# Window attention after a group norm, on eight cores: the softmax denominator and a normalisation change engines, and TensorE's loop gets other waits and branches

## The chip, the cores and the metric

The kernel runs on all 8 cores of one Trainium2 chip. Each core takes one of the 8 images and shares nothing with the others. The metric is device time in microseconds (us) of the slowest core. Before the change the median of three runs is 644.82 us (642.74 to 644.97). Times inside an execution come from one profiled execution, on its slowest core; they count from that core's first instruction.

## The reference, cut to what matters

```python
def _gn(v, G=32, eps=1e-5):              # group norm, 4 channels to a group, no scale and no bias
    g = v.reshape(B_, G, C_ // G, H_, W_)
    ...
    return ((g - m) / jnp.sqrt(s + eps)).reshape(v.shape)

# x: (8, 128, 224, 224); windows of 7 x 7 pixels, 4 heads of 32 channels
qkv = jnp.einsum('bcxy,oc->boxy', xw, w_qkv)                      # xw: one window each
scores = jnp.einsum('bnhd,bmhd->bnmh', q, k) * scale
attn = jax.nn.softmax(scores, axis=-1)                            # axis -1 is the head
out = jnp.einsum('bnmh,bmhd->bnhd', attn, v)
out = jnp.einsum('bchw,oc->bohw', out, w_proj)
x = x + out                                                       # what is returned
```

The softmax runs over the four heads of one pair of pixels, not over the keys. Its maximum and its denominator are therefore taken over four planes of equal shape, one for each head.

## The kernel before

Channels lie on the 128 partitions. A core's image is 50,176 pixels in window order; it is read in strips of 1568 pixels that stay in SBUF, and the results are stored from the same place. While the strips arrive, VectorE takes their mean and variance. Then the scales of the group norm are folded into the weights of queries and keys, and the main part begins: 64 units of 16 windows (784 pixels), and within a unit two octets of 8 windows (392 pixels).

The main part is a software pipeline written out by hand. In step t every engine does one piece of work for each stage, and the stages belong to different units; `steps([(stage, offset), ...])` writes the list, and an offset of -2 means that step t works on unit t-2. GpSimd, VectorE, ScalarE and SyncE have all 64 steps written out. TensorE runs a loop of two steps to a turn, and it runs it twice: first one turn on zeros while the strips are still being loaded, then the real 32 turns (`Fori` over `round_`). Because the first real steps lack some stages, `If` on the turn number leaves those out.

The stages of step t, in the order in which an engine's queue holds them:

- TensorE (`step`): `first_k`, `first_q` (octet 0 of unit t, three passes each for 32-bit accuracy), `project_second(t-5)`, `second_q`, `second_k` (octet 1), `attend(t-4)` (values times attention into `ps_out`), `scores(t)` (into `ps_scores`), `first_v`, `second_v` (unit t-2), `project_first(t-4)` (output weights, again into `ps_out`).
- ScalarE: copies keys and queries out of PSUM as they come, `normalise(t-2)` (writes `xn`, the input of the values), `copy_attended(t-4)` (`att_out_high`), `next_high_part(t+2)` (`xn_high`), `exp(t-1)`, and the two copies of the values of unit t-2.
- VectorE: the two residual additions of unit t-5 (they read `ps_out`), `reciprocal(t-2)`, `low_of_attended(t-4)` (`att_out_low`, reads `ps_out` and `att_out_high`), `max_of_heads(t)` and `subtract_max(t)` (both read `ps_scores`).
- GpSimd: `sum_halves(t-2)` and `sum_heads(t-2)` (the denominator), `next_low_part(t+1)` (`xn_low`), `normalise_attention(t-3)` (`att`, the exponentials times the reciprocal).

Each engine's queue runs in order, and waits on semaphores tie the queues together. Four of them matter below. `attend` waits until both residual additions of the unit before it are done (`s_res`), since these read the bank it overwrites. `copy_attended` waits for `attend`. `low_of_attended` waits for `copy_attended` (`s_oh`), and stands ahead of `max_of_heads` in VectorE's queue. `scores` waits for the last keys and queries and until `subtract_max` has emptied `ps_scores` (`s_free`). On TensorE a wait is an instruction of its own that also takes the count back (`wait_ge(...).then_inc(..., -1)`).

Of the kernel before, what the change touches and what calls it, by code (L numbers as in the profile page):

```python
# [17 lines left out]
def window_attention_groupnorm_kernel(nc, x, w_qkv_t, w_proj_t, group_mean, out):  # L18
# [43 lines left out]
    with ctx:  # L62
# [45 lines left out]
        half = sb("half", [P, 2, PN])  # L108
        den = sb("den", [P, 2, PN])
        rden = sb("rden", [P, 2, PN])  # L110
# [40 lines left out]
        s_half = sem("half_sums_ready")  # L151
        s_den = sem("denominator_ready")
        s_r = sem("reciprocal_ready")
# [7 lines left out]
        s_k_copied = [sem(f"octet{o}_k_copied") for o in range(2)]  # L161
        s_q_copied = [sem(f"octet{o}_q_copied") for o in range(2)]
# [28 lines left out]
        def unit_tokens(u):  # L191
            return xn[:, u % 2, :, 0:N]
# [67 lines left out]
        def _(pool):  # L260
# [37 lines left out]
            def sum_halves(u):  # L298
                a = expd[:, u % EXPS, :, :]
                pool.wait_ge(s_e, u + 1)  # L300

                need(pool, s_den, u)
                pool.tensor_tensor(half[:, :, :], a[:, 0:2, :], a[:, 2:4, :],  # L303
                                   ALU.add).then_inc(s_half, 1)

            def sum_heads(u):
                pool.wait_ge(s_half, u + 1)

                need(pool, s_r, u - 1)
                pool.tensor_tensor(den[:, u % 2, :], half[:, 0, :], half[:, 1, :],  # L310
                                   ALU.add).then_inc(s_den, 1)

            def normalise_attention(u):
# [4 lines left out]
                                   rden[:, u % 2, :].unsqueeze(1).broadcast_to([P, NH, PN]),  # L318
# [6 lines left out]
            steps([(sum_halves, -2), (sum_heads, -2), (next_low_part, 1), (normalise_attention, -3)])  # L325
            normalise_attention(NUNIT - 3)
            sum_halves(NUNIT - 2)
            sum_heads(NUNIT - 2)
            sum_halves(NUNIT - 1)
            sum_heads(NUNIT - 1)  # L330
# [3 lines left out]
        def _(act):  # L334
# [9 lines left out]

            act.wait_ge(s_w, 48)
# [43 lines left out]
            def copy_first_k(u):  # L389
                copy_k(u, 0, ps_even, s_k_copied[0])  # L390

            def copy_first_q(u):
                copy_q(u, 0, ps_odd, s_q_copied[0])

            def copy_second_q(u):
                copy_q(u, 1, ps_even, s_q_copied[1])
# [7 lines left out]
            def copy_second_k(u):  # L404
                copy_k(u, 1, ps_odd, s_k_copied[1])

            def exp(u):
                a = expd[:, u % EXPS, :, :]
                act.wait_ge(s_sub, u + 1)
                act.activation(a, a, ACT.Exp, scale=-SCALE).then_inc(s_e, 1)  # L410

            def copy_attended(u):
# [10 lines left out]
                   (normalise, -2), (copy_attended, -4), (next_high_part, 2), (exp, -1),  # L423
                   (copy_first_v, -2), (copy_second_v, -2)], NUNIT - 1)
            copy_first_k(NUNIT - 1)
            copy_first_q(NUNIT - 1)
            copy_second_q(NUNIT - 1)
            copy_second_k(NUNIT - 1)
            normalise(NUNIT - 3)
            copy_attended(NUNIT - 5)  # L430
            exp(NUNIT - 2)
            copy_first_v(NUNIT - 3)
            normalise(NUNIT - 2)
            copy_second_v(NUNIT - 3)
            exp(NUNIT - 1)
            copy_attended(NUNIT - 4)
            normalise(NUNIT - 1)
            copy_first_v(NUNIT - 2)
            copy_second_v(NUNIT - 2)
# [372 lines left out]
```

## Time and profile before

| | |
|---|---|
| median of three runs | 644.82 us |
| span of the profiled execution, first to last instruction | 641.1 us (the eight cores: 639.0 to 641.1) |
| busy share of the span: TensorE matmul, weight load | 89%, 82% |
| VectorE, GpSimd, ScalarE | 90%, 84%, 72% |
| granted TensorE clock, mean of the span | 0.965 |
| moved by DMA | 64.85 MB, mean 101 GB/s |

The profiled execution has no time of its own beside its span; the runs take 1.6 to 3.9 us more than 641.1, which is the part around the first and last instruction. The profile has three parts. To about 80 us the strips are loaded, and TensorE runs its first turn on zeros. From about 95 to 127 us the pipeline fills. From 127 us, the first `attend`, to 615 us, the last one inside the loop, it runs evenly, 59 steps in all; the last 26 us empty it. In rows below, "x128" behind a matmul group is the count of records: one `attend` is 64 matmuls of the program and 128 records.

### The profile page before, as it was taken

The page shows a single profiled execution, that of the slowest core. Times are in us where ns is not written, and L with a number is a line of the kernel's source. Part 1 is how long each engine was busy: PE and PEld are TensorE (multiplying, and loading weights), DVE is VectorE, ACT ScalarE, POOL GpSimd, SP SyncE. Part 2 cuts the span into 40 slices and gives each one's busy share as a digit, 9 for nine tenths or more (in the row PEclk, how much of TensorE's full clock was granted, in tenths as well). Part 3 has the DMA queues.
Part 4 walks back from the last instruction along what each step waited for, and adds up shares of the span by engine and source line. Part 5 has one row for each costly group of instructions (what it writes and reads, how often), then busy time and mean ns, then how long its engine had stood idle before and what let it go on. Part 6 is the DMA issues. An engine that isn't in the chain of part 4 may idle for free. (4 is left out here: it accounts for less than half of the span.)

```text
span 641.1 us, 42151 instructions; the slowest of 8 cores (639.0 to 641.1 us)
## 1 busy us (share of the span) xinstructions
PE 569.9 (89%) x19201; PEld 523.9 (82%) x19201; DVE 576.0 (90%) x524; ACT 459.5 (72%) x643; POOL 537.3 (84%) x277
## 2 busy tenths in 40 slices
PE   0863177899999999999999999999999999999997
PEld 0563146899999999999999999999999999999985
DVE  2877874899999999999999999999999999999986
ACT  0001005888888888888888888888888888888883
POOL 9002003899999999999999999999999999999993
PEclk9976677999999999999999999999999999999999
DMA  8999920001333333333333333311111111000013
GB/s 236 330 324 322 326 90 1 1 1 50 100 101 100 100 101 101 100 101 101 100 100 101 101 100 101 100 51 51 51 50 50 51 50 50 37 39 38 38 75 128
DMA packets 13276, 64.85 MB, mean 101 GB/s; under 512 B 1472, under 2 KB 3392, under 8 KB 13248
## 3 DMA queue, kind: packets, MB, share of 16 engines
q1 hardware_dynamic: 13248, 64.56, 31.2%
q14 instruction: 21, 0.17, 0.1%
q8 instruction: 7, 0.11, 0.1%
HBM read 38.86 MB, written 25.69 MB: 101 GB/s over the span
## 5 line engine op out<-in xcount | busy, mean ns | idle before, releaser
L317 POOL TENSOR_TENSOR att<-expd,rden 128x1568 f32<-128x1568 f32 x63 | 223.0, 3540 | 0.0
L735 DVE RECIPROCAL rden<-den 128x392 f32<-128x392 f32 x64 | 166.6, 2603 | 12.1 <-POOL den L310 5.5
L283 POOL TENSOR_TENSOR xn_low<-pixels,xn_high 128x784 fp32r<-128x784 f32 x64 | 119.0, 1860 | 42.5 <-ACT xn_high L343 42.5
L303 POOL TENSOR_TENSOR half<-expd 128x784 f32<-128x784 f32 x64 | 120.9, 1889 | 8.9 <-ACT expd L410 8.7
L529 PE MATMUL ps_scores<-queries,keys 32*64 32x49 f32 x8448 | 103.7, 232 | 22.7 <-issue 10.8
L720 DVE TENSOR_REDUCE smax<-ps_scores 128x392 f32<-128x1568 f32 x64 | 113.8, 1778 | 10.8 <-PE ps_scores L529 10.8
L529 PEld LDWEIGHTS ps_scores<-queries,keys 32*64 32x64 f32 x8448 | 96.9, 133 | 31.1 <-issue 31.1
L727 DVE TENSOR_TENSOR expd<-smax,ps_scores 128x1568 f32<-128x1568 f32 x64 | 114.4, 1787 | 2.2
L539 PEld LDWEIGHTS ps_out<-att,values 49*32 49x32 f32 x7936 | 78.6, 105 | 23.9 <-issue 23.9
L410 ACT ACTIVATE expd<-expd 128x1568 f32<-128x1568 f32 x64 | 96.2, 1503 | 0.8 <-DVE expd L727 0.8
L539 PE MATMUL ps_out<-att,values 49*32 49x49 f32 x7936 | 85.6, 213 | 5.8 <-issue 4.3
L666 DVE BATCH_NORM_STATS2 bn<-pixels 128x6 f32<-128x392 f32 x128 | 62.6, 555 | 24.3 <-DMA pixels<-x 24.0
L343 ACT ACTIVATE xn_high<-pixels 128x784 fp32r<-128x784 f32 x64 | 54.1, 847 | 38.4 <-DMA pixels<-x 38.4
L485 PE MATMUL ps_even<-w_qkv,xn 128*128 128x128 f32 x528 | 77.8, 291 | 0.1
L740 DVE TENSOR_TENSOR pixels<-ps_out,pixels 128x392 f32<-128x392 f32 x124 | 64.4, 561 | 9.3 <-DVE expd L727 0.5
L485 PE MATMUL ps_odd<-w_qkv,xn 128*128 128x128 f32 x528 | 71.3, 279 | 0.0
L310 POOL TENSOR_TENSOR den<-half 128x392 f32<-128x392 f32 x64 | 66.0, 1031 | 5.0
L485 PEld LDWEIGHTS ps_even<-w_qkv,xn 128*128 128x128 f32 x528 | 65.6, 195 | 4.1 <-issue 0.2
L364 ACT ACTIVATE xn<-pixels,coef 128x784 f32<-128x784 f32 x64 | 67.0, 1048 | 0.0
L485 PEld LDWEIGHTS ps_odd<-w_qkv,xn 128*128 128x128 f32 x528 | 65.9, 196 | 0.0
L378 ACT ACTIVATE keys<-ps_even,bias 128x392 f32<-128x392 f32 x64 | 37.7, 589 | 36.4 <-PE ps_even L480 36.4
L371 ACT ACTIVATE queries<-ps_even,bias 128x392 f32<-128x392 f32 x64 | 37.6, 588 | 30.8 <-PE ps_even L480 30.7
(81 smaller groups left out, 975.0 us busy)
## 6 DMA issues: line engine op xcount, KB each, us to landing
pixels<-x SPq DMA_DIRECT2D x47, 784.0 KB, 19.5
out<-pixels SPq DMA_DIRECT2D x30, 784.0 KB, 5.0
out<-pixels SPq DMA_DIRECT2D x8, 196.0 KB, 2.1
pixels<-x SPq DMA_DIRECT2D x4, 196.0 KB, 21.2
w_qkv<-w_qkv_t SPq DMA_DIRECT2D x1, 192.0 KB, 8.7
w_proj<-w_proj_t SPq DMA_DIRECT2D x1, 64.0 KB, 8.7
group<-group_mean SPq DMA_DIRECT2D x1, 64.0 KB, 8.9
```

What stands on the lines that cost most here:

```text
L283: pool.tensor_tensor(xn_low[:, u % RING, :], unit_pixels(u), plain(xn_high[:, u % RING, :]), ALU.subtract).then_inc(s_low, 1)
L303: pool.tensor_tensor(half[:, :, :], a[:, 0:2, :], a[:, 2:4, :], ALU.add).then_inc(s_half, 1)
L310: pool.tensor_tensor(den[:, u % 2, :], half[:, 0, :], half[:, 1, :], ALU.add).then_inc(s_den, 1)
L317: pool.tensor_tensor(att[:, u % RING, :, :], expd[:, u % EXPS, :, :], rden[:, u % 2, :].unsqueeze(1).broadcast_to([P, NH, PN]), ALU.mult). ...
L364: act.activation(unit_tokens(u), by_window(unit_pixels(u)), ACT.Identity, scale=coef[:, 0:1], bias=coef[:, 1:2]).then_inc(s_xn, 1)
L410: act.activation(a, a, ACT.Exp, scale=-SCALE).then_inc(s_e, 1)
L485: mm = pe.matmul(ps[:, a * C:(a + 1) * C], xn[:, u % 2, w:w + 2, :].rearrange("p j n -> p (j n)"), w_qkv[:, 2 * C:3 * C], start=True, stop ...
L529: mm = pe.matmul(ps_s[j * HALF:(j + 1) * HALF, h, a * N:(a + 1) * N], keys[rows, u % RING, t:t + HALF], queries[rows, u % RING, t:t + N], ...
L539: mm = pe.matmul(banks[h * HD:(h + 1) * HD, j, a * N:(a + 1) * N], values[rows, u % RING, a, h * HD:(h + 1) * HD], att[rows, u % RING, h, ...
L720: dve.tensor_reduce(smax[:, :], ps_s[:, :, 0:PN].rearrange("p h n -> p n h"), AX.X, ALU.max).then_inc(s_max, 1)
L727: dve.tensor_tensor(expd[:, u % EXPS, :, :], smax[:, :].unsqueeze(1).broadcast_to([P, NH, PN]), ps_s[:, :, 0:PN], ALU.subtract).then_inc(s ...
L735: dve.reciprocal(rden[:, u % 2, :], den[:, u % 2, :]).then_inc(s_r, 1)
```

## The change

The reciprocal of the denominator is no longer taken on VectorE: ScalarE takes the logarithm of the denominator (`log_of_denominator`) and then the exponential of its negative (`reciprocal`). The denominator itself, on GpSimd in two additions before, is one reduction over the heads on VectorE (`sum_of_heads`). GpSimd, without these additions, takes over `normalise` from ScalarE. ScalarE does `next_high_part` ahead of `copy_attended`. On TensorE the counts of octet 1's queries and keys become one semaphore (`s_second`), the waits on `s_free` and `s_xn` move ahead of `attend`, and one `If` covers `attend`, `scores`, the values and the projection, with an `Else` that holds a second copy of the last three for the first turns. In ScalarE's program the table set that has both functions is loaded once, at its start.

```diff
-        rden = sb("rden", [P, 2, PN])
+        rden = sb("rden", [P, EXPS, PN])
...
 (GpSimd)
-            def sum_halves(u):
-                a = expd[:, u % EXPS, :, :]
-                pool.wait_ge(s_e, u + 1)
-                need(pool, s_den, u)
-                pool.tensor_tensor(half[:, :, :], a[:, 0:2, :], a[:, 2:4, :],
-                                   ALU.add).then_inc(s_half, 1)
-
-            def sum_heads(u):
-                pool.wait_ge(s_half, u + 1)
-                need(pool, s_r, u - 1)
-                pool.tensor_tensor(den[:, u % 2, :], half[:, 0, :], half[:, 1, :],
-                                   ALU.add).then_inc(s_den, 1)
+            def normalise(u):
+                pool.wait_ge(s_v_ps, 2 * (LEAD + u - RING + 1))
+                pool.tensor_scalar(unit_tokens(u), by_window(unit_pixels(u)), coef[:, 0:1], coef[:, 1:2],
+                                   ALU.mult, ALU.add).then_inc(s_xn, 1)
...
-            steps([(sum_halves, -2), (sum_heads, -2), (next_low_part, 1), (normalise_attention, -3)])
+            steps([(normalise_attention, -3), (normalise, -1), (next_low_part, 2)])
...
 (ScalarE)
+            act.preload_act_table_set("natural_log_exp_and_others")
...
-            def normalise(u):
-                loaded(u)
-                act.wait_ge(s_v_ps, 2 * (LEAD + u - RING + 1))
-                act.activation(unit_tokens(u), by_window(unit_pixels(u)), ACT.Identity,
-                               scale=coef[:, 0:1], bias=coef[:, 1:2]).then_inc(s_xn, 1)
...
+            def log_of_denominator(u):
+                act.wait_ge(s_den, u + 1)
+                act.activation(den[:, u % 2, :], den[:, u % 2, :], ACT.Ln).then_inc(s_ln, 1)
+
+            def reciprocal(u):
+                act.wait_ge(s_ln, u + 1)
+                need(act, s_o_ps, LEAD + u - EXPS + 1 if u >= EXPS else 0)
+                act.activation(rden[:, u % EXPS, :], den[:, u % 2, :], ACT.Exp,
+                               scale=-1.0).then_inc(s_r, 1)
...
             steps([(copy_first_k, 0), (copy_first_q, 0), (copy_second_q, 0), (copy_second_k, 0),
-                   (normalise, -2), (copy_attended, -4), (next_high_part, 2), (exp, -1),
-                   (copy_first_v, -2), (copy_second_v, -2)], NUNIT - 1)
+                   (next_high_part, 2), (copy_attended, -4), (exp, -1), (log_of_denominator, -2),
+                   (copy_first_v, -2), (copy_second_v, -2), (reciprocal, -2)])
...
 (TensorE)
             def first_v(u):
-                pe.wait_ge(s_xn, 1).then_inc(s_xn, -1)
                 project_v(u, 0, ps_even).then_inc(s_v_ps, 1)
...
             def scores(u):
-                pe.wait_ge(s_q_copied[1], 1).then_inc(s_q_copied[1], -1)
-                pe.wait_ge(s_k_copied[1], 1).then_inc(s_k_copied[1], -1)
-                pe.wait_ge(s_free, 1).then_inc(s_free, -1)
+                pe.wait_ge(s_second, 2).then_inc(s_second, -2)
...
                 second_q(t)
                 second_k(t)
+                pe.wait_ge(s_free, 1).then_inc(s_free, -1)
+                pe.wait_ge(s_xn, 1).then_inc(s_xn, -1)
                 with pe.If(turn >= ATTEND_FROM):
                     attend(t - 4)
-                scores(t)
-                with pe.If(turn >= VALUES_FROM):
+                    scores(t)
                     first_v(t - 2)
                     second_v(t - 2)
                     project_first(t - 4)
+                with pe.Else():
+                    scores(t)
+                    with pe.If(turn >= VALUES_FROM):
+                        first_v(t - 2)
+                        second_v(t - 2)
+                        project_first(t - 4)
...
 (VectorE)
-                need(dve, s_den, u - EXPS + 3)
+                need(dve, s_o_ps, LEAD + u - EXPS + 1 if u >= EXPS else 0)
                 dve.tensor_tensor(expd[:, u % EXPS, :, :],
...
-            def reciprocal(u):
-                dve.wait_ge(s_den, u + 1)
-                dve.reciprocal(rden[:, u % 2, :], den[:, u % 2, :]).then_inc(s_r, 1)
+            def sum_of_heads(u):
+                dve.wait_ge(s_e, u + 1)
+                need(dve, s_r, u - 1)
+                dve.tensor_reduce(den[:, u % 2, :], expd[:, u % EXPS, :, :].rearrange("p h n -> p n h"), AX.X,
+                                  ALU.add).then_inc(s_den, 1)
...
-            steps([(add_first_residual, -5), (add_second_residual, -5), (reciprocal, -2),
+            steps([(add_first_residual, -5), (add_second_residual, -5), (sum_of_heads, -2),
                    (low_of_attended, -4), (max_of_heads, 0), (subtract_max, 0)])
```

The last units, which are written out behind the lists, are changed to match.

TensorE's program, from the second pass over queries and keys in the first step of a turn, before; names in brackets are the semaphores an instruction waits for (`octet1_q_copied` and `octet1_k_copied` are the copies of octet 1, `scores_used` is `s_free`, `unit_normalised` is `s_xn`):

```order
28 L479 MATMUL ps_odd<-xn_low,w_high 128x392
29 L480 MATMUL ps_odd<-xn_high,w_low 128x392
30 L575 COMPARE_AND_BRANCH
31 L539 MATMUL ps_out<-att,values 32x49 [waits attention_ready,octet_residual_added]
32 L539 MATMUL ps_out<-att,values 32x49 x63
33 L575 UNCONDITIONAL_BRANCH
34 L529 MATMUL ps_scores<-queries,keys 64x49 [waits octet1_q_copied,octet1_k_copied,scores_used]
35 L529 MATMUL ps_scores<-queries,keys 64x49 x63
36 L578 COMPARE_AND_BRANCH
37 L485 MATMUL ps_even<-w_qkv,xn 128x128 [waits unit_normalised]
```

The same place in the changed program:

```order
28 L465 MATMUL ps_odd<-xn_low,w_high 128x392
29 L466 MATMUL ps_odd<-xn_high,w_low 128x392
30 L560 COMPARE_AND_BRANCH [waits scores_used,unit_normalised]
31 L522 MATMUL ps_out<-att,values 32x49 [waits attention_ready,octet_residual_added]
32 L522 MATMUL ps_out<-att,values 32x49 x63
33 L512 MATMUL ps_scores<-queries,keys 64x49 [waits octet1_q_and_k_copied]
34 L512 MATMUL ps_scores<-queries,keys 64x49 x63
35 L471 MATMUL ps_even<-w_qkv,xn 128x128 x4
```

Between the matmuls of `attend` and those of `scores` stood a branch and three waits; one wait is left. Between `scores` and the values stood a branch and a wait; nothing is left. Two waits have moved to the place ahead of `attend`.

ScalarE's program of one step, from the copy of octet 1's keys to the copy of the next unit's first keys, before:

```order
57 L378 ACTIVATE keys<-ps_odd,bias 128x392
58 L364 ACTIVATE xn<-pixels,coef 128x16x49
59 L418 ACTIVATE att_out_high<-ps_out 128x2x8x49
60 L343 ACTIVATE xn_high<-pixels 128x784
61 L410 ACTIVATE expd<-expd 128x1568
62 L385 ACTIVATE values<-ps_even 128x512
63 L385 ACTIVATE values<-ps_odd 128x512
64 L378 ACTIVATE keys<-ps_even,bias 128x392
```

The same step in the changed program:

```order
61 L360 ACTIVATE keys<-ps_odd,bias 128x392
62 L331 ACTIVATE xn_high<-pixels 128x784
63 L411 ACTIVATE att_out_high<-ps_out 128x2x8x49
64 L392 ACTIVATE expd<-expd 128x1568
65 L396 ACTIVATE den<-den 128x392
66 L367 ACTIVATE values<-ps_even 128x512
67 L367 ACTIVATE values<-ps_odd 128x512
68 L402 ACTIVATE rden<-den 128x392
69 L360 ACTIVATE keys<-ps_even,bias 128x392
```

The normalisation (`xn`) has left the place ahead of `att_out_high`, and `xn_high` has moved into it. The logarithm stands between `exp` and the first copy of the values, the second exponential between the second copy of the values and the next keys.

## Rows read from the trace of the kernel before

**Rows 1.** Busy us by engine, first to last attend of the loop.
```profile
core 2: us, PE busy (x) PEld busy (x) DVE busy (x) ACT busy (x) POOL busy (x), PEclk, DMA share, GB/s
127.16:615.17 488.01, 478.62 (x17111) 451.41 (x17111) 469.26 (x354) 420.33 (x591) 483.39 (x237) 1.00 0.23 74
```

**Rows 2.** Timeline of TensorE: the first attend and what precedes it, the last one.
```profile
start us, us, engine line op out<-in xcount [idle before <-releaser]
126.90 0.34 PE L480 MATMUL ps_odd<-xn_high,w_low 128*128 128x392 f32 x1
127.16 1.05 PE L539 MATMUL ps_out<-att,values 49*32 49x49 f32 x92
...
615.17 1.37 PE L539 MATMUL ps_out<-att,values 49*32 49x49 f32 x128
```

**Rows 3.** Timeline of GpSimd, one even step.
```profile
307.99 1.03 POOL L310 TENSOR_TENSOR den<-half 128x392 f32<-128x392 f32 x1
308.98 1.86 POOL L283 TENSOR_TENSOR xn_low<-pixels,xn_high 128x784 fp32r<-128x784 f32 x1
310.80 3.54 POOL L317 TENSOR_TENSOR att<-expd,rden 128x1568 f32<-128x1568 f32 x1
314.29 1.89 POOL L303 TENSOR_TENSOR half<-expd 128x784 f32<-128x784 f32 x1
316.26 1.03 POOL L310 TENSOR_TENSOR den<-half 128x392 f32<-128x392 f32 x1
```

**Rows 4.** Timeline of VectorE, the same step.
```profile
309.05 2.60 DVE L735 RECIPROCAL rden<-den 128x392 f32<-128x392 f32 x1 [0.17 <-POOL den L310]
311.57 0.91 DVE L746 TENSOR_TENSOR att_out_low<-ps_out,att_out_high 128x784 fp32r<-128x784 f32 x1
312.40 1.78 DVE L720 TENSOR_REDUCE smax<-ps_scores 128x392 f32<-128x1568 f32 x1
314.21 1.79 DVE L727 TENSOR_TENSOR expd<-smax,ps_scores 128x1568 f32<-128x1568 f32 x1
316.15 1.04 DVE L740 TENSOR_TENSOR pixels<-ps_out,pixels 128x392 f32<-128x392 f32 x2
```

**Rows 5.** Timeline of TensorE, the same step.
```profile
309.03 1.38 PE L539 MATMUL ps_out<-att,values 49*32 49x49 f32 x128
310.54 1.54 PE L529 MATMUL ps_scores<-queries,keys 32*64 32x49 f32 x128
...
316.92 0.34 PE L480 MATMUL ps_odd<-xn_high,w_low 128*128 128x392 f32 x1
317.33 1.38 PE L539 MATMUL ps_out<-att,values 49*32 49x49 f32 x128
```

**Rows 6.** Timeline of ScalarE, the same step.
```profile
309.50 1.05 ACT L364 ACTIVATE xn<-pixels,coef 128x784 f32<-128x784 f32 x1
310.45 0.82 ACT L418 ACTIVATE att_out_high<-ps_out 128x784 fp32r<-128x784 f32 x1
...
313.31 0.59 ACT L385 ACTIVATE values<-ps_even 128x512 f32<-128x512 f32 x1
314.09 0.60 ACT L385 ACTIVATE values<-ps_odd 128x512 f32<-128x512 f32 x1 [0.19 <-PE ps_odd L485]
315.17 0.59 ACT L378 ACTIVATE keys<-ps_even,bias 128x392 f32<-128x392 f32 x1 [0.47 <-PE ps_even L480]
```

**Rows 7.** Groups by line: busy, mean ns; idle before, releaser.
```profile
L343 ACT ACTIVATE xn_high<-pixels 128x784 fp32r<-128x784 f32 x64 | 54.1, 847 | 38.4 <-DMA pixels<-x 38.4
L346 ACT ACTIVATE w_proj_high<-w_proj 128x128 fp32r<-128x128 f32 x1 | 0.3, 310 | 10.2 <-DMA group<-group_mean 10.2
L262 POOL MEMSET xn_high<- 128x1568 f32 x1 | 1.4, 1404 | 0.0
```

**Rows 8.** Timeline of TensorE in the tail, behind the loop.
```profile
632.22 1.38 PE L539 MATMUL ps_scores<-att,values 49*32 49x49 f32 x128 [0.22 <-PEq L633]
633.86 1.37 PE L539 MATMUL ps_scores<-att,values 49*32 49x49 f32 x128 [0.26 <-PEq L640]
635.16 1.58 PE L623 MATMUL ps_scores<-queries,w_proj 128*128 128x392 f32 x4
```

**Rows 9.** Timeline of TensorE in its first turn, on zeros.
```profile
34.76 0.46 PE L529 MATMUL ps_scores<-queries,keys 32*64 32x49 f32 x26
40.46 1.78 PE L529 MATMUL ps_scores<-queries,keys 32*64 32x49 f32 x102 [5.25 <-issue]
```

**Rows 10.** Instruction queues: packets, MB, share; 30 to 65, 105 to 112, 127 to 615.
```profile
q8 instruction: 4, 0.07, 0.7%
...
q8 instruction: 1, 0.02, 1.1%
...
q1 hardware_dynamic: 6480, 36.13, 23.0%
q14 instruction: 18, 0.15, 0.1%
```

More of the change, by code:

```diff
@@ L160, in window_attention_groupnorm_kernel @@
         s_xn = sem("unit_normalised")
-        s_k_copied = [sem(f"octet{o}_k_copied") for o in range(2)]
-        s_q_copied = [sem(f"octet{o}_q_copied") for o in range(2)]
+        s_k_copied = sem("octet0_k_copied")
+        s_second = sem("octet1_q_and_k_copied")
+        s_q_copied = sem("octet0_q_copied")
         s_v_copied = [sem(f"octet{o}_v_copied") for o in range(2)]
@@ L323, in next_low_part @@
                     low_part(u)
-            steps([(sum_halves, -2), (sum_heads, -2), (next_low_part, 1), (normalise_attention, -3)])
+            steps([(normalise_attention, -3), (normalise, -1), (next_low_part, 2)])
             normalise_attention(NUNIT - 3)
[L327 to L330, printed above, removed]
+            normalise(NUNIT - 1)
             normalise_attention(NUNIT - 2)
@@ L389, in copy_first_k @@
             def copy_first_k(u):
[L390 removed]
+                copy_k(u, 0, ps_even, s_k_copied)
             def copy_first_q(u):
[L393 removed]
+                copy_q(u, 0, ps_odd, s_q_copied)
             def copy_second_q(u):
[L396 removed]
+                copy_q(u, 1, ps_even, s_second)
             def copy_first_v(u):
@@ L422, in _ @@
             steps([(copy_first_k, 0), (copy_first_q, 0), (copy_second_q, 0), (copy_second_k, 0),
-                   (normalise, -2), (copy_attended, -4), (next_high_part, 2), (exp, -1),
-                   (copy_first_v, -2), (copy_second_v, -2)], NUNIT - 1)
[L425 to L434, printed above, removed]
+                   (next_high_part, 2), (copy_attended, -4), (exp, -1), (log_of_denominator, -2),
+                   (copy_first_v, -2), (copy_second_v, -2), (reciprocal, -2)])
             exp(NUNIT - 1)
-            copy_attended(NUNIT - 4)
-            normalise(NUNIT - 1)
+            copy_attended(TAIL)
             copy_first_v(NUNIT - 2)
+            log_of_denominator(NUNIT - 2)
             copy_second_v(NUNIT - 2)
-            copy_attended(NUNIT - 3)
+            reciprocal(NUNIT - 2)
+            log_of_denominator(NUNIT - 1)
+            reciprocal(NUNIT - 1)
+            copy_attended(TAIL + 1)
             copy_first_v(NUNIT - 1)
@@ L591, in _ @@
             given(s_low, LEAD)
-            given(s_xn, LEAD)
-            given(s_k_copied[0], LEAD)
-            given(s_q_copied[0], LEAD)
-            given(s_q_copied[1], LEAD)
-            given(s_k_copied[1], LEAD)
+            given(s_xn, LEAD + 2)
+            given(s_k_copied, LEAD)
+            given(s_q_copied, LEAD)
+            given(s_second, 2 * LEAD)
             given(s_v_copied[0], LEAD + 3)
@@ L635, in _ @@
                 with pe.If(late < 1):
+                    copied(s_xn)
                     copied(s_v_copied[0])
@@ L643, in _ @@
                 with pe.If(late < 1):
+                    copied(s_xn)
                     copied(s_v_copied[0])
@@ L770, in _ @@
             dve.wait_ge(s_tail, 2).then_inc(s_res, 2)
-            reciprocal(NUNIT - 2)
-            reciprocal(NUNIT - 1)
+            sum_of_heads(NUNIT - 1)
+            normalise_last(NUNIT - 1)
             add_first_residual(TAIL)
```

16 lines of the change are left out of this document (7 added, 9 removed).

## The prediction

> **What bounds the kernel now.** I read the busy table of the even stretch first. Of its 488.01 us GpSimd is busy for 483.39, TensorE for 478.62, VectorE for 469.26 and ScalarE for 420.33, at a granted clock of 1.00 throughout [rows 1]. Three engines are nearly full, so the table alone names no bound; the timelines do. From the first attend at 127.16 to the last in the loop at 615.17 there are 59 steps [rows 2], hence (615.17 − 127.16) / 59 = 8.271 us for one. On GpSimd the four operations of a step follow one another with no gap that the trace shows, and the denominator's second addition comes back after 316.26 − 307.99 = 8.27 us [rows 3]. GpSimd's queue therefore sets the step. TensorE is close behind. If nothing but its own work counted, the next attend would start 0.26 us after the last second_k matmul, as the first attend did (127.16 − 126.90, [rows 2]); that one starts at 316.92, so the loop would take 316.92 + 0.26 − 309.03 = 8.15 us instead of the 8.30 of that step [rows 5].
>
> VectorE is the third. The denominator arrives from GpSimd at about 309.0, the reciprocal runs from 309.05 to 311.65 [rows 4], and low_of_attended stands behind it, although the copy that it also needs ended at 310.45 + 0.82 = 311.27 [rows 6]. So the reciprocal is on the path: GpSimd's denominator releases it, and it holds up low, maximum, subtraction and residuals, after which attend may start.
>
> **GpSimd's part of the change.** Both additions leave, 1.89 + 1.03 us, and the normalisation of 784 elements with scale and offset comes in. No such operation is in the trace. From below, the memset of 1568 elements took 1.404 us [rows 7], 0.70 for half as many; from above, an addition of two tensors gives 784 results in 1.89 [rows 3]. With one input it should lie nearer the lower one: I take 1.0. The two operations that stay have a pitch of 1.82 and 3.49 (308.98 to 310.80 to 314.29), so GpSimd needs 5.31 + 1.0 = 6.3 us a step, with ends of 6.0 and 7.2. All are below 8 us, so this edit costs nothing; it would bind only above 8.03 − 5.31 = 2.7. GpSimd will wait.
>
> **VectorE's part.** The reciprocal's 2.60 leaves and the sum over four heads, 1568 elements to 392, arrives. The maximum has the same shape and took 1.78 [rows 4]; I take that. The ends are 0.52 (one 392-wide addition, half of the pair's 1.04) and the reciprocal's 2.60. Its input, an exponential of the step before, is long there. It can start when the residuals end, 0.14 us ahead of attend, and ends at 309.05 + 1.78 = 310.83, ahead of the copy's end at 311.27. Up to 2.2 us it costs nothing, as low then waits for the copy.
>
> With this, the wait that takes the reciprocal's place is the chain attend → copy_attended → low → maximum → subtraction → residuals → attend. Its links by the rows of one step: attend to the start of the copy 310.45 − 309.03 = 1.42; copy 0.82; to low 0.03 (an estimate, the small gap between dependent instructions elsewhere in these rows); low to maximum 312.40 − 311.57 = 0.83; maximum to subtraction 1.81; to the residuals 1.94; residuals 1.04; to attend 317.33 − 317.19 = 0.14 [rows 4 to 6]. The sum is 8.03 us.
>
> **TensorE's part.** Between attend and scores a branch and two of three waits go. The distance in the loop is 310.54 − 309.03 = 1.51 [rows 5]; behind the loop, where one wait and no branch lies between an attend and the next matmuls, it is 635.16 − 633.86 = 1.30 [rows 8]. That is 0.21 less, and 8.15 − 0.21 = 7.94 for TensorE's own loop, a shade under the chain. The two waits that come ahead of attend have lower end zero: the sequencer handles them while the second_k matmuls run, and both events (subtraction at 316.00, xn far earlier) are past. Upper end: all of the 0.21 comes back there, 8.15. Zero is nearer, as TensorE's queue is full at that place, with matmuls 0.17 us apart. The branch and wait between scores and values may give another 0.1 that I do not count. In the first steps, where attend is skipped, nothing hides the waits, and the Else copy has to be read in: the ramp is between −0.8 (four steps of 0.21) and +5.25, the stop that one run of identical matmuls shows in the first turn, while an instruction packet was moved [rows 9, 10]. I take +1.
>
> **ScalarE's part.** normalise, 1.05, leaves. high takes its place in about 0.85 [rows 7], from 309.50 to 310.35, so copy_attended still starts when attend is done, at 310.45 [rows 6]. The logarithm and the second exponential work on 392 elements. Activations of 128 and 784 elements took 0.31 and 0.847 [rows 7]; between them 392 comes to 0.53, and these two are the ends. If one of them loads a table of functions each time, the cost is far above; the single set that the program loads at its start should spare that. The logarithm is done before the first copy of the values, which waits for TensorE. The second exponential falls into the 0.47 us before the keys' copy at 315.17, the second copy of the values ending at 314.69 [rows 6]. So 0.53 would move the keys by some 0.06 where the queue runs as before; but the values come 0.21 earlier relative to attend, and so leave it room. At 0.85 the keys, and the second pass over them, slip by about 0.2.
>
> **The sum.** 59 × (8.271 − 8.03) = 14.2 us less; ramp +1. In the tail 0.22 and 0.26 us of waits before two attends [rows 8] could go, and I count nothing. Together −13.2. The profiled execution's span is 641.1 us, of which 627.9 remain. The runs lie 1.6 to 3.9 above that span, the median 3.7: 644.8 − 13.2 = 631.6, stated as 631.5. The own range of this case is 7.9 to 8.13 us a step: 59 × 0.37 = 22 and 59 × 0.14 = 8 us less, so 623 to 637.
>
> **Rivals.**
>
> TensorE binds at 8.15, since the removed waits come back ahead of attend. For it: TensorE is the second fullest engine. Against it: the 1.30 of the tail. 59 × 0.12 = 7.1 us less, 637.
>
> The gain is eaten. The exponential on ScalarE takes 0.85 or more and delays the keys by some 0.2, and TensorE with them: 8.15 + 0.1 or so, 641.6 to 648. The 0.47 gap speaks for it, the room above against it.
>
> GpSimd stays the bound, with a normalisation above 2.96 us, or VectorE's sum takes more than the reciprocal: for each 0.1 us above 8.27, 5.9 us more; 648 to 670. Against it: the three rows that give 1.89 or less.
>
> Slower, by TensorE's program. Its loop gets a second copy of scores, values and one projection: 128 + 16 + 3 = 147 records a step. A turn of two steps has 2 × 17111 / 59 = 580 now [rows 1], and would have 874, which the branch over the Else has to jump across. If its instructions no longer stay loaded, each turn stops at least once. A stop took 5.25 us while the strips were arriving [rows 9]; with transfers at a share of 0.23 I take half, 2.6: 30 turns × 2.6 = 79 us, 710 us. The bounds are 0 and 158. It decides from one stop of 0.25 us per step on. Against it: from 127 to 615 us TensorE's instruction queue, q8, moves nothing at all [rows 10], so the loop of 580 records is held.
>
> On this the Trainium skill ("Runtime: NRT & Kernel Launch", Instruction fetch mechanics) says that a taken branch whose target is outside a window of two blocks of 256 instructions forces a fetch. By that rule the present loop would stop each turn as well, so the trace disagrees. The same section gives TensorE room for 2048 instructions; with a load for each matmul the 874 records would be some 1750, and the loop would still fit. By the one number the result is the 710 of this rival, by the other the forecast.
>
> **How the numbers follow.** The forecast has 0.57, TensorE at 8.15 0.13, the eaten gain 0.08, GpSimd or VectorE above the old step 0.08, the program's loading 0.14. A difference under 0.5%, 3.2 us, could not be told from no change here: faster is below 641.6, slower above 648.0. So faster 0.70, same 0.08, slower 0.22. The range 623 to 652 leaves out most of the last case and the far end of the one before it.
>
> **What would show it.** Steps of 8.03 us between attends; low_of_attended waiting for ScalarE's copy; GpSimd idle for some 1.7 us a step with a normalisation near 1.0; a sum near 1.78; attend to scores near 1.30; logarithm and exponential near 0.53, with no idle time on TensorE ahead of second_k; no packets of q8 in the loop. The forecast is wrong if a step is 8.15 or longer, if low waits for VectorE's own sum, or if matmuls of one run lie microseconds apart.

## The result, and the profile after

The changed kernel takes 1145.59 us (median of 4 runs, 1145.03 to 1149.98) against 644.89 for the one before: a ratio of 1.780, 95% interval 1.776 to 1.785. The prediction was 631.5, with 623 to 652 as its range. It had named what happened, as the last of its rivals, but with a chance of 0.14 and a price of 710 us.

Three rows of the page of the profile after: busy time of the engines (PE is TensorE, PEld its weight loads, DVE VectorE, ACT ScalarE, POOL GpSimd), the granted clock in 40 slices in tenths, and the queue of TensorE's instructions (packets, MB, share).

```profile
PE 733.9 (64%) x19201; PEld 660.5 (58%) x19201; DVE 613.2 (54%) x524; ACT 469.1 (41%) x707; POOL 419.6 (37%) x213
...
PEclk9767778777889877878878788887777777787779
...
q8 instruction: 291, 4.77, 2.1%
```

No engine is full any more; the fullest is busy for 64% of the span. q8 moved 7 packets before and moves 291 now, 4.77 / 291 = 0.016 MB each. [Rows 10] has the row of before that answers to it: nothing on q8 from 127 to 615 us. The timeline of TensorE, one turn of two steps (start, duration, what it is; in brackets the idle time before it and what ended it, "issue" being nothing that the profile shows, "PEq" TensorE's own sequencer):

```profile
601.44 1.19 PE L512 MATMUL ps_scores<-queries,keys 32*64 32x49 f32 x93
604.78 0.55 PE L512 MATMUL ps_scores<-queries,keys 32*64 32x49 f32 x35 [2.16 <-issue]
...
614.21 0.66 PE L464 MATMUL ps_even<-xn_high,w_high 128*128 128x392 f32 x1 [6.36 <-PEq L481]
614.67 0.53 PE L465 MATMUL ps_even<-xn_low,w_high 128*128 128x392 f32 x1
...
617.69 0.34 PE L466 MATMUL ps_even<-xn_high,w_low 128*128 128x392 f32 x1
...
619.81 0.46 PE L512 MATMUL ps_scores<-queries,keys 32*64 32x49 f32 x27
622.17 1.25 PE L512 MATMUL ps_scores<-queries,keys 32*64 32x49 f32 x101 [1.90 <-issue]
...
630.89 0.54 PE L464 MATMUL ps_even<-xn_high,w_high 128*128 128x392 f32 x1 [4.96 <-PEq L481]
```

There are two kinds of stop. One cuts the run of 128 matmuls of `scores` in two, after 93 records in one step and after 27 in the other: equal instructions without a wait between them, as in the first turn of the kernel before [rows 9]. The other, longer, stands before `first_k`, where TensorE has just jumped over the Else. Behind it matmuls take 0.53 us for some 3 us, then 0.34 again. The same turn by windows (length, busy time of each engine with records, granted clock, DMA share, GB/s), then its two pieces behind the stop, then the main part from its first attend to the last one in the loop, 59 steps as before the change:

```profile
core 0: us, PE busy (x) PEld busy (x) DVE busy (x) ACT busy (x) POOL busy (x), PEclk, DMA share, GB/s
601.44:636.61 35.17, 19.80 (x588) 18.21 (x581) 17.19 (x13) 14.57 (x23) 12.67 (x6) 0.85 0.17 50
614.20:617.30 3.10, 3.09 (x10) 3.10 (x11) 0.00 (x0) 1.17 (x2) 0.00 (x0) 0.50 0.02 5
617.30:620.30 3.00, 2.97 (x162) 2.52 (x160) 2.77 (x2) 2.23 (x4) 0.28 (x1) 0.99 0.02 5
146.02:1110.87 964.85, 633.53 (x17111) 579.98 (x17111) 499.93 (x354) 429.53 (x649) 373.46 (x177) 0.80 0.13 42
```

After a stop of 6 us the clock is granted at 0.50, its lower level of 1.2 GHz, and then at 0.99; before the change the main part had 1.00 [rows 1]. And the waits of TensorE over the same 964.85 us (total, times, longest):

```profile
PE ps_even L464 <- PEq L481: 222.9, 57, 6.4
PE ps_scores L512 <- issue: 108.5, 59, 2.4
```

So a step takes 964.85 / 59 = 16.35 us on average, and (222.9 + 108.5) / 59 = 5.62 us of it are stops. The groups of the operations that the change moved or added (busy time, mean ns of one; idle time before them and what ended it):

```profile
L308 POOL TENSOR_TENSOR att<-expd,rden 128x1568 f32<-128x1568 f32 x63 | 221.2, 3512 | 354.9 <-ACT rden L402 354.9
L727 DVE TENSOR_REDUCE den<-expd 128x392 f32<-128x1568 f32 x64 | 189.1, 2955 | 0.9 <-DVE expd L718 0.4 <-DVE pixels L733 0.2
L711 DVE TENSOR_REDUCE smax<-ps_scores 128x392 f32<-128x1568 f32 x64 | 114.6, 1791 | 131.4 <-PE ps_scores L512 131.4
...
L301 POOL TENSOR_SCALAR xn<-pixels,coef 128x784 f32<-128x784 f32 x64 | 64.7, 1012 | 0.0
...
L402 ACT ACTIVATE rden<-den 128x392 f32<-128x392 f32 x64 | 33.4, 522 | 0.0
L396 ACT ACTIVATE den<-den 128x392 f32<-128x392 f32 x64 | 33.3, 520 | 0.5 <-DVE den L727 0.5
```

The normalisation (1.012 us) and the two activations (0.52) came out as estimated. The sum over the heads did not: 2.955 us, where the maximum of the same shape takes 1.79. That is a second fault, hidden here behind the first.

### The profile page after: what moved, and what is told of

Its sections match the earlier page's. It is cut to its first block and busy times, and to the rows that moved or that the text cites. A ratio compares the mean times of both kernels' runs of the same rounds, so it can differ in the third digit from the quotient of the medians.

```text
span 1143.3 us, 42017 instructions; the slowest of 8 cores (1130.9 to 1143.3 us)
## 1 busy us (share of the span) xinstructions
PE 733.9 (64%) x19201; PEld 660.5 (58%) x19201; DVE 613.2 (54%) x524; ACT 469.1 (41%) x707; POOL 419.6 (37%) x213
## 3 DMA queue, kind: packets, MB, share of 16 engines
q8 instruction: 291, 4.77, 2.1%
## 5 line engine op out<-in xcount | busy, mean ns | idle before, releaser
L464 PE MATMUL ps_even<-xn_high,w_high 128*128 128x392 f32 x132 | 67.3, 510 | 229.3 <-PEq L481 228.2
L512 PE MATMUL ps_scores<-queries,keys 32*64 32x49 f32 x8448 | 124.8, 247 | 136.4 <-issue 125.9
L727 DVE TENSOR_REDUCE den<-expd 128x392 f32<-128x1568 f32 x64 | 189.1, 2955 | 0.9 <-DVE expd L718 0.4
L464 PEld LDWEIGHTS ps_even<-xn_high,w_high 128*128 128x128 f32 x132 | 35.1, 266 | 251.0 <-issue 250.8
L367 ACT ACTIVATE values<-ps_even 128x512 f32<-128x512 f32 x64 | 38.2, 597 | 163.0 <-PE ps_even L471 163.0
L471 PE MATMUL ps_even<-w_qkv,xn 128*128 128x128 f32 x528 | 103.0, 355 | 0.2
L471 PEld LDWEIGHTS ps_even<-w_qkv,xn 128*128 128x128 f32 x528 | 87.3, 250 | 5.3 <-issue 0.5
L471 PE MATMUL ps_odd<-w_qkv,xn 128*128 128x128 f32 x528 | 89.8, 327 | 0.0
L471 PEld LDWEIGHTS ps_odd<-w_qkv,xn 128*128 128x128 f32 x528 | 85.5, 245 | 0.0
L739 DVE TENSOR_TENSOR att_out_low<-ps_out,att_out_high 128x784 fp32r<-128x784 f32 x60 | 58.3, 972 | 23.6 <-ACT att_out_high L411 23.1
```

Of the source, the lines that this page charges most:

```text
L464: pe.matmul(ps[:, 0:TOK], w_high[:, w, :], high, start=True, stop=False)
L471: mm = pe.matmul(ps[:, a * C:(a + 1) * C], xn[:, u % 2, w:w + 2, :].rearrange("p j n -> p (j n)"), w_qkv[:, 2 * C:3 * C], start=True, stop ...
L512: mm = pe.matmul(ps_s[j * HALF:(j + 1) * HALF, h, a * N:(a + 1) * N], keys[rows, u % RING, t:t + HALF], queries[rows, u % RING, t:t + N], ...
L727: dve.tensor_reduce(den[:, u % 2, :], expd[:, u % EXPS, :, :].rearrange("p h n -> p n h"), AX.X, ALU.add).then_inc(s_den, 1)
```

## The experiments

### The program of TensorE's loop

Theory 1: TensorE's instructions no longer stay loaded, because of the second copy in the Else. Theory 2: the denominator's longer way over three engines makes TensorE wait, and the stops are those waits.

**e1_no_else** takes the Else away and leaves all else of the change.

```diff
                 with pe.If(turn >= ATTEND_FROM):
                     attend(t - 4)
-                    scores(t)
-                    first_v(t - 2); second_v(t - 2); project_first(t - 4)
-                with pe.Else():
-                    scores(t)
-                    with pe.If(turn >= VALUES_FROM): ...
+                scores(t)
+                with pe.If(turn >= VALUES_FROM):
+                    first_v(t - 2); second_v(t - 2); project_first(t - 4)
```

> The changed kernel without the Else: attend under one If, scores outside, values and projection under a second If, as before; all moves between engines and all other edits of the waits stay. Theory 1 (TensorE's longer loop no longer stays loaded): q8 falls from 291 packets to about 7, the stops of 2 to 6 us inside runs of matmuls go, and what is left is VectorE's queue with the sum at 2.95 us: 2.95 + 0.03 + 0.83 + 1.81 + 1.94 + 1.17 = 8.7 us a step, 59 x (8.7 - 8.27) = 27 us over before, about 670 us. Theory 2 (the longer way of the denominator over VectorE, ScalarE and GpSimd makes TensorE wait, and the stops are its wait): nothing or little changes, above 1000 us.

Measured: 654.16 us, ratio 1.0195 (1.0176 to 1.0213) to 641.77 for before on that chip; 7 packets on q8. 1145.59 − 654.16 = 491 us go with the Else, 654.16 − 641.77 = 12 stay. VectorE's timeline shows what they are:

```profile
311.22 2.97 DVE L722 TENSOR_REDUCE den<-expd 128x392 f32<-128x1568 f32 x1
314.09 0.98 DVE L734 TENSOR_TENSOR att_out_low<-ps_out,att_out_high 128x784 fp32r<-128x784 f32 x1
314.97 1.79 DVE L706 TENSOR_REDUCE smax<-ps_scores 128x392 f32<-128x1568 f32 x1
316.80 1.79 DVE L713 TENSOR_TENSOR expd<-smax,ps_scores 128x1568 f32<-128x1568 f32 x1
318.73 1.04 DVE L728 TENSOR_TENSOR pixels<-ps_out,pixels 128x392 f32<-128x392 f32 x2
319.69 2.97 DVE L722 TENSOR_REDUCE den<-expd 128x392 f32<-128x1568 f32 x1
```

No idle time stands in these rows: VectorE sets the step, 319.69 − 311.22 = 8.47 us, and 59 × (8.47 − 8.27) = 12 us. The expectation of 8.7 had taken durations for the sum and the residuals; by starts the sum takes 2.87 and the residuals 0.96, since an instruction begins about 0.1 us before the one ahead of it ends.

The main part of e1_no_else, from its own first to its last attend, for comparison with the 964.85 us above:

```profile
125.37:624.84 499.47, 474.90 (x17111) 449.55 (x17111) 488.30 (x355) 423.09 (x650) 376.37 (x177) 1.00 0.20 73
```

TensorE is busy for 474.90 / 59 = 8.05 us a step here, at a clock of 1.00, and for 633.53 / 59 = 10.74 with the Else, at 0.80. The Else thus costs 5.62 us in stops and 2.69 in matmuls at the lower clock, less the 0.42 of idle time that e1_no_else has: 7.89 us a step, and 59 × 7.89 = 465 us. The other 26 of the 491 lie outside the main part: the first attend starts 20.7 us later (146.02 against 125.37), and the time from the last attend to the end is 5.2 us longer.

**e2_else_alone** is the other half: the kernel before, with the If and Else of the changed one and nothing else.

> The kernel before with one edit: the If over attend, scores, values and projection and the Else with its second copy; no other wait and no engine is changed. Theory 1: about 280 packets more on q8, a turn of two steps near 35 us and the whole near 1100 us. Theory 2: 645 us, as before, and 7 packets.

Measured: 1157.05 us, ratio 1.805 (1.799 to 1.811), 291 packets. Waits of its TensorE, 160 to 1100 us:

```profile
PE ps_even L478 <- PEq L495: 231.5, 54, 7.2
PE ps_scores L529 <- issue: 92.0, 57, 2.5
```

The same two stops, with the reciprocal still on VectorE and the additions on GpSimd: the moves between engines have no part in them. Theory 2 has fallen.

**e3_else_one_step** has the Else in one step of two, **e5_longer_if_one_step** adds code to that which only the first turn runs.

```diff
+                if t == 0:            # e3: the Else of the changed kernel
...
+                else:                 # and the two Ifs of e1_no_else
...
+                if t == 1:            # e5 alone
+                    with pe.If(turn < 1):
+                        for _ in range(45):
+                            pe.matmul(ps_odd[:, 0:16], queries[:, 0, 0:C], queries[:, 0, 0:16], ...)
```

> The changed kernel with the Else in the first of the two steps of a turn only: 580 + 147 = 727 records a turn in place of 874. Theory 1a (the amount of program in the loop decides, and this one still fits): q8 at 7 to 8 packets and the time of the kernel without any Else, about 670 us. Theory 1b (any taken branch over code that is not run has to fetch its target): at least one stop a turn, 30 packets or more, 30 x 5 us more than that, about 800 to 900 us. Theory 2: above 1000 us.

> The kernel with the Else in one step of two, with 45 small matmuls more (90 records) under an If at the end of the turn that only the first turn runs: 727 + 90 = 817 records in the loop, between the 727 that were held and the 874 that were not; what the other turns run is unchanged. Theory 1a (a threshold in the amount of program, past which every packet of the loop is read again each turn): either the loop is still held, 8 to 9 packets on q8 and about 655 us, or, if the threshold lies below 817, some 9 packets a turn, about 280 in all, and 1100 us or a little less. Theory 1c (only what does not fit is read again): some 30 to 60 packets, and 700 to 850 us.

Measured: e3 655.30 us, ratio 1.0211 (1.0189 to 1.0232), the time of e1_no_else; e5 1163.08, ratio 1.812 (1.808 to 1.817). Their rows of q8, e3 first:

```profile
q8 instruction: 8, 0.13, 0.1%
```

```profile
q8 instruction: 290, 4.75, 2.0%
```

A taken branch over code that isn't run costs nothing that the time shows as long as the loop is held, that is, stays loaded (theory 1b has fallen), and 45 matmuls that all turns but one jump over cost 508 us. With 727 records in the loop q8 moves nothing between the first and the last attend. With 817 it moves 265 packets there, nine in each of 29.5 turns, where e1_no_else moves 7 in its whole execution. So more is read again than the part that does not fit (theory 1c has fallen); that it is the whole loop is read from this number. Lengths between 727 and 817 were not tried. Nor was it separated whether the length of the loop decides, or the place of its end in the program, or the number of jumps over code in a turn: e3 has one, e5 and the changed kernel have two.

### The sum over the heads

All kernels from here on are e1_no_else with further edits.

**e4_two_additions** replaces the reduction by two additions on VectorE, as GpSimd had them before. To make room for the half sums, the reciprocal's tile has two places in place of four.

```diff
-                dve.tensor_reduce(den, expd "p h n -> p n h", AX.X, ALU.add)
+                dve.tensor_tensor(half, a[:, 0:2, :], a[:, 2:4, :], ALU.add)
+                dve.tensor_tensor(den, half[:, 0, :], half[:, 1, :], ALU.add)
...
-        rden = sb("rden", [P, EXPS, PN])
+        rden = sb("rden", [P, 2, PN])
```

> The changed kernel without the Else, and the sum over the heads on VectorE as two additions (784 and 392 elements) in place of one reduction (the reciprocal's tile has two places instead of four, to make room for the half sums). If the reduction at 2.95 us is what binds without the Else: the sum falls to about 1.5 us, low waits for ScalarE's copy, and the step comes to 8.0 to 8.15 us, 631 to 638 us. If the chain over ScalarE's logarithm and exponential or TensorE's own waits bind: the time stays with that of the kernel without the Else, 660 or more.

Measured: 674.27 us, ratio 1.051 (1.049 to 1.053): slower still, for the reason of neither case. VectorE's timeline from the first units on:

```profile
108.73 0.97 DVE L724 TENSOR_TENSOR half<-expd 128x784 f32<-128x784 f32 x1
109.74 0.57 DVE L727 TENSOR_TENSOR den<-half 128x392 f32<-128x392 f32 x1
...
115.82 3.62 DVE L724 TENSOR_TENSOR half<-expd 128x784 f32<-128x784 f32 x1 [0.21 <-DVE expd L715]
119.48 1.26 DVE L727 TENSOR_TENSOR den<-half 128x392 f32<-128x392 f32 x1
```

GpSimd's in the same stretch:

```profile
111.11 1.85 POOL L285 TENSOR_TENSOR xn_low<-pixels,xn_high 128x784 fp32r<-128x784 f32 x1 [4.76 <-ACT xn_high L333]
115.07 3.54 POOL L310 TENSOR_TENSOR att<-expd,rden 128x1568 f32<-128x1568 f32 x1 [2.11 <-ACT rden L404]
118.58 1.74 POOL L303 TENSOR_SCALAR xn<-pixels,coef 128x784 f32<-128x784 f32 x1
```

While GpSimd is idle, the two additions take 0.97 and 0.57 us. When the product has started at 115.07, the addition issued at 115.82 ends at 119.44: 0.83 us after the product's end at 118.61, so it ran only when GpSimd was through. GpSimd's normalisation beside it takes 1.74 instead of 1.01. The two engines exclude each other here. The Trainium skill ("SBUF — State Buffer", SBUF: two separate sides) says just that of an operation of VectorE with two inputs in SBUF beside one of GpSimd that reads SBUF: one lock, held for the whole instruction. The trace agrees. A reduction has one input, and its length does not hang on GpSimd: it is 2.955 on average in the changed kernel, where GpSimd mostly waits, and 2.97 in e1_no_else, where it is busier. Over the whole execution the two additions of e4 average 1.92 and 1.29 us, together more than that, and VectorE, with hardly any idle time in the main part (501.43 us busy of 516.59), sets the step again.

**e6_sum_in_place_order** leaves the reduction and changes the order of its reads; it adds four neighbouring pixels of a head, not the heads of a pixel, so it leaves out the sum that the softmax needs and serves for its time alone.

```diff
-    expd[...].rearrange("p h n -> p n h")
+    expd[...].rearrange("p h (n k) -> p (h n) k", k=NH)
```

> The changed kernel without the Else, where the sum reads its 1568 values in the order in which they lie, four neighbours to one result, in place of four values that lie 392 apart; it thus adds four pixels of one head in place of four heads of one pixel. If the distance of the values is what makes the sum 2.97 us where the maximum of the same shape takes 1.78: the sum falls to about 1.7 us, VectorE's step to 8.47 - 1.2 = 7.2, low waits for ScalarE's copy, the step is 8.0 and the time 628 us or near. If reading from SBUF, or adding, is what costs: it stays at 2.97 and 654 us.

Measured: 632.68 us, ratio 0.9861 (0.9845 to 0.9877). Its groups:

```profile
L706 DVE TENSOR_REDUCE smax<-ps_scores 128x392 f32<-128x1568 f32 x64 | 114.0, 1781 | 13.9 <-PE ps_scores L512 13.9
L722 DVE TENSOR_REDUCE den<-expd 128x392 f32<-128x1568 f32 x64 | 113.8, 1778 | 0.9 <-DVE expd L713 0.4 <-DVE pixels L728 0.2
...
L734 DVE TENSOR_TENSOR att_out_low<-ps_out,att_out_high 128x784 fp32r<-128x784 f32 x60 | 58.5, 975 | 44.8 <-ACT att_out_high L411 44.8
```

Now the sum is as long as the maximum, 1.78, and low waits for ScalarE's copy. The distance of the values was what cost 1.18 us: reading SBUF 392 values apart is slow, while the maximum reads PSUM 512 apart at full pace. The Trainium skill ("SBUF — State Buffer", Door 1: The DMA port swizzle) has a rule on lines of 16 bytes, where a read that finds only one value in each pays a penalty; 392 values of 4 bytes apart is such a read, and the trace agrees.

**e7_heads_innermost** and **e8_heads_innermost_out** make this a kernel that computes the reference: the exponentials are stored with the heads side by side. GpSimd's product then reads them 4 apart (e7) or writes `att` 392 apart (e8).

```diff
-        expd = sb("expd", [P, EXPS, NH, PN])
+        expd = sb("expd", [P, EXPS, PN, NH])
...
+    subtract_max: smax.unsqueeze(2), ps_s "p h n -> p n h"
+    normalise_attention (e7): expd "p n h -> p h n"
+    normalise_attention (e8): att "p h n -> p n h", rden.unsqueeze(2)
```

> The changed kernel without the Else, and the exponentials stored with the four heads of a pixel side by side: subtract_max writes and the sum reads them in that order, ScalarE's exp is unchanged, GpSimd's product reads them 4 apart and writes att as before. If the sum falls to about 1.7 us, subtract_max stays near 1.8 and the product below 5 us, GpSimd's step is 5 + 2.9 = 7.9 and nothing on VectorE binds: the chain over ScalarE's copy or TensorE does, 8.0 us a step, 628 us. If the product is over 5.3 us, GpSimd binds and it is 650 or more; if the sum stays at 2.97, 654.

> The same with GpSimd's product in the other order: it reads the exponentials as they lie and writes att 392 apart. Same two cases as for the one before; whichever of both products is shorter gives the lower time if GpSimd binds, and both are equal, near 628 us, if it does not.

Measured: e7 636.19 us, ratio 0.9911 (0.9895 to 0.9927), the product at 4.40 us; e8 634.88, ratio 0.9895 (0.9878 to 0.9912), the product at 3.13. Both are about 1% faster than the kernel before. VectorE in one step of e8:

```profile
310.34 1.77 DVE L722 TENSOR_REDUCE den<-expd 128x392 f32<-128x1568 f32 x1
312.85 0.97 DVE L734 TENSOR_TENSOR att_out_low<-ps_out,att_out_high 128x784 fp32r<-128x784 f32 x1 [0.73 <-ACT att_out_high L411]
313.74 1.78 DVE L706 TENSOR_REDUCE smax<-ps_scores 128x392 f32<-128x1568 f32 x1
315.55 1.79 DVE L713 TENSOR_TENSOR expd<-smax,ps_scores 128x1568 f32<-128x1568 f32 x1
317.48 1.04 DVE L728 TENSOR_TENSOR pixels<-ps_out,pixels 128x392 f32<-128x392 f32 x2
318.44 1.78 DVE L722 TENSOR_REDUCE den<-expd 128x392 f32<-128x1568 f32 x1
```

The step is 318.44 − 310.34 = 8.10 us, and the 0.73 us ahead of low is the wait that the prediction put in the reciprocal's place.

### TensorE's waits, and the chain

**e9_waits_of_before** is e8 with TensorE's waits where they were: two semaphores for octet 1's queries and keys, `s_free` ahead of `scores`, `s_xn` ahead of the values.

> The kernel with the heads innermost (product written 392 apart), with TensorE's waits of before: two semaphores for octet 1's queries and keys and the wait on scores_used between attend and scores, the wait on unit_normalised ahead of the values. If these waits cost what the prediction put on them, attend to scores goes from 1.30 back to 1.5 us; TensorE's own loop, some 7.95, goes to 8.15 and takes the place of the chain at 8.10: 3 us or a little more over the version with the waits moved, about 638. The chain itself does not hold scores, only the attend; if scores are late by 0.2 and the maximum waits for them, nothing else changes. Rival: the waits cost nothing in either place, same time within 0.3%.

Measured: 639.62 us, ratio 0.9968 (0.9956 to 0.9980), 4.7 us over e8. Its attend and scores, and under them those of e1_no_else, which has the moved waits and both branches:

```profile
313.83 1.38 PE L524 MATMUL ps_out<-att,values 49*32 49x49 f32 x128
315.35 1.53 PE L514 MATMUL ps_scores<-queries,keys 32*64 32x49 f32 x128
```

```profile
311.45 1.37 PE L522 MATMUL ps_out<-att,values 49*32 49x49 f32 x128 [0.44 <-PEq L531]
312.75 1.54 PE L512 MATMUL ps_scores<-queries,keys 32*64 32x49 f32 x128
```

1.52 against 1.30: the two waits are worth 0.22 us. The branch between attend and scores is still there at 1.30, so it costs nothing.

**e10_attend_by_bank** is e8 with attend in two halves, **e11_by_bank_else_one_step** has the Else of e3 besides.

```diff
-                pe.wait_ge(s_res, 2).then_inc(s_res, -2)
-                attend_in(u, ps_o)
+                for j in range(2):
+                    pe.wait_ge(s_res, 1).then_inc(s_res, -1)
+                    for a in range(PAIRS): ...   # the matmuls into bank j
```

> The kernel with the heads innermost, and attend in two halves: first the 32 matmuls into the first bank of ps_out, after the first residual addition, then those into the second bank, after the second addition. If the chain attend, copy, low, maximum, subtraction, residuals sets the step at 8.10, the second addition (0.52) and half of attend (0.69) now lie beside each other, the chain falls to about 7.6 and TensorE's own loop binds at 7.95 to 8.1: 626 to 635 us. If something else sets 8.10, the time stays; if the wait inside attend costs more than 0.15, it is slower, 640 or more.

> The same with the If and Else of the changed kernel in the first of the two steps of a turn (727 records in the loop, which were held before). If the branches between attend, scores and values cost TensorE time where it binds, one step of two becomes 0.1 to 0.2 shorter: 3 to 6 us less than the version without. If the branches are hidden, the time is the same within 0.3%. q8 stays at 8 packets.

Measured: 641.73 and 641.92 us, ratios 1.0001 (0.9992 to 1.0011) and 1.0001 (0.9988 to 1.0014): the gain of e8 is gone. TensorE in e10:

```profile
314.87 1.61 PE L536 MATMUL ps_out<-att,values 49*32 49x49 f32 x128
316.42 1.55 PE L512 MATMUL ps_scores<-queries,keys 32*64 32x49 f32 x128
```

attend to scores takes 1.55 us, 0.25 more than with the banks in turn. That is the last of the expected cases, a price above 0.15. Whether it is the wait or the new order of the matmuls was not separated. TensorE now binds, and there the Else of one step gives nothing either: the branches that it removes are worth no more than the jump that it adds.

**e12_copy_by_bank** shortens the chain elsewhere: e8 with the copy and low each cut in two, one bank each.

```diff
+                    for j in range(2):        # ScalarE, and low_of_attended on VectorE likewise
+                        act.activation(att_high[:, u % 2, :, j, :], ps_o[:, j, 0:PN] ...).then_inc(s_oh, 1)
```

> The kernel with the heads innermost (product written 392 apart), where ScalarE's copy_attended and VectorE's low_of_attended are cut in two, one bank of ps_out each, so that low begins when half of the copy is done. If the chain attend, copy, low, maximum, subtraction, residuals sets the step at 8.10: copy and low together take about 0.45 + 0.5 + 0.5 in place of 0.83 + 0.03 + 0.89, the chain falls to about 7.8, TensorE's own loop binds at 7.95 to 8.0, and the time is 626 to 630 us. If TensorE's loop already stands at 8.1 and only looks released by the residuals, the time stays within 0.3% of 635. If two short instructions on each engine cost more than they save, it is above 638.

Measured: 632.22 us, ratio 0.9828 (0.9812 to 0.9844) to 643.26 for before on that chip: the fastest of all. VectorE on core 4:

```profile
310.01 1.04 DVE L741 TENSOR_TENSOR att_out_low<-ps_out,att_out_high 128x392 fp32r<-128x392 f32 x2 [0.54 <-ACT att_out_high L412]
...
317.98 1.04 DVE L741 TENSOR_TENSOR att_out_low<-ps_out,att_out_high 128x392 fp32r<-128x392 f32 x2 [0.55 <-ACT att_out_high L412]
```

The step is 7.97 us, which is TensorE's own loop (7.94 in the prediction): from 127 to 595 us TensorE of core 4 is busy for 467.59 of 468.00 us. The time is 2 us over the expected range, as not every core keeps the clock: core 4 spans 622.7 us at a granted clock of 0.967, core 0 632.1 at 0.948.

## Why the prediction was wrong

**The program's loading** was the rival that came true, and two steps of the prediction's case on it failed. The first is the argument against it: that q8 moves nothing from 127 to 615 us [rows 10] shows that 580 records are held, and nothing about 874. In the runs 727 records were held, and 817 were not. What spoke for 874 was the room of 2048 instructions for TensorE in the Trainium skill ("Runtime: NRT & Kernel Launch", Instruction fetch mechanics), against some 1750 with their loads. By the same estimate 817 records are some 1630; the trace does not agree, and if it is the length that decides, the limit met here lies lower. That section of the Trainium skill also says that a taken branch out of a window of two blocks forces a fetch. This would have given the right direction, but not for the reason seen here: e3 jumps from the end of its 727 records back to their start in every turn, and q8 moves nothing between its first and its last attend. The second is the price, 30 turns × 2.6 us, upper end 158: it let one fetch a turn stand for all. The loop that is not held reads nine packets in every turn, with four stops, 11.2 us together, and about 5.4 us more at the lower clock. Less the idle time that goes, this is some 15.8 a turn, 465 us in the main part, and 491 in all.

**VectorE's sum** is a failed term of the forecast itself: 1.78 taken, 2.955 measured. The shape was the maximum's, the source not: PSUM there, values 392 apart in SBUF here; in order in SBUF it is 1.78 (e6). The upper end, the reciprocal's 2.60, was not an upper end, as nothing ties a reduction to a reciprocal. The sum's size alone turns the forecast of 631.5 into 654.

**What held.** With the sum at 1.78 and without the Else, e6 takes 632.68. GpSimd's normalisation at 1.01 (1.0 taken), the logarithm and exponential at 0.52 (0.53), GpSimd no longer the bound, low waiting for ScalarE's copy. The chain measures 8.10 for 8.03, with 0.06 of it from low to maximum (0.89 for 0.83). Attend to scores is 1.30, as taken; that the branch had a part in the 0.21 is not so. The 1 us put on the ramp cannot be told from the differences between cores: the first attend starts at 127.16 us before, at 125.37 in e1_no_else, at 125.78 in e3, and between 123.1 and 126.5 on the cores of e8. TensorE's loop with the waits of before, reckoned at 8.15, is 8.18 in e9, and 7.97 with the waits moved, in e12; so they do not come back ahead of attend, and the rival that said so has fallen.

## What to carry to other kernels

Before code is doubled in a loop, count the loop's instructions: q8's row in the profile tells whether it is held, but a row of zero says nothing on the reserve, and past the limit every turn pays (15.8 us here). A row prices an operation only if its operands lie in the same memory at the same spacing, and if no other engine needs the same lock. And a change of many parts is worth taking apart: here the moves between engines and the moved waits gain 1% once the Else is gone and the order of one read is mended.

## What the runs showed of the hardware

- TensorE's loop of 727 records a turn ran with 8 packets on q8 in the whole execution, that of 817 with 290, though 45 of its matmuls run in one turn only.
- In the changed kernel a stop inside a run of matmuls took about 2 us (108.5 / 59 = 1.8), one behind the jump over the Else 3.9 on average (222.9 / 57) and 6.4 at most; behind the longest the first 3.1 us of matmuls ran at a granted clock of 0.50.
- An addition of two tensors in SBUF on VectorE took 0.97 us alone and 3.62 beside GpSimd's product. GpSimd's product of 1568 values took 3.57 us with all operands in order, 4.40 reading one of them 4 apart, and 3.13 writing 392 apart and reading in order.
